# Second self-attention of a decoder kernel: scores one quad ahead, another order of work in a turn

### What is the reference?

```python
def _L1_attn_ref(x, w_qkv, w_out):
    B, S, E = x.shape
    H, D = 16, E // 16
    qkv = x @ w_qkv
    q, k, v = jnp.split(qkv, 3, axis=-1)
    q, k, v = q.reshape(B, H, S, D), k.reshape(B, H, S, D), v.reshape(B, H, S, D)
    qk = jnp.einsum('bhqd,bhkd->bhqk', q, k) / D ** 0.5
    causal = jnp.where(jnp.tril(jnp.ones((S, S), dtype=bool)), 1.0, -10000.0)
    attn = jax.nn.softmax(qk + causal, axis=-1)
    o = jnp.einsum('bhqk,bhkd->bhqd', attn, v).reshape(B, S, E)
    return o @ w_out
# x = _layernorm(x + _L1_attn_ref(x, ...))
```

### What was edited?

The scores of a quad are computed one turn earlier, and the minima with them. A turn of TensorE begins with the back transposes. ScalarE takes the exponentials in two pairs, with the second pair's copy of the quad before and the copy of projected rows between them, and `sums_out` stands at the end. Block transposes of VectorE come behind the minima, the order of projections becomes queries, keys, values, the transposes of rows come a turn earlier, and the parts of the normalisation are spread over turns.

```diff
 # TensorE
             def row_transposes(b):
                 pe.wait_ge(*FFN0("x_ready", 1 if b == 0 else 2))
-                if b:
-                    pe.wait_ge(*G("v_ready", b))
...
             def outputs_back(k):
-                n = k + 2
-                b, j = n // 4, n % 4
+                b, j = (k + 2) // 4, (k + 2) % 4
                 pe.wait_ge(*G("ot_ready", k + 1))
-                if b + 1 < BATCH:
-                    pe.wait_ge(*G(("xT_ready", "k_copied", "q_copied", "v_copied")[j], b + 2))
-                elif j == 0 and n < NQUADS:
+                if k:
+                    pe.wait_ge(*G("o_ready", k))
+                if j == 0 and b + 1 < BATCH:
+                    pe.wait_ge(*G("xT_ready", b + 2))
+                if j == 0 and b >= 2:
+                    pe.wait_ge(*G("y_ready", b - 1))
+                if j == 1 and b < BATCH:
                     pe.wait_ge(*G("v_ready", b + 1))
-                elif k:
-                    pe.wait_ge(*G("o_ready", k))
-                    if n == NQUADS:
-                        pe.wait_ge(*G("y_ready", BATCH - 1))
+                if j >= 2 and b + 1 < BATCH:
+                    pe.wait_ge(*G(("k_copied", "v_copied")[j - 2], b + 2))
...
             row_transposes(0)
-            keys(0, 0)
-            queries(0, 0)
-            values(0, 0)
+            queries(0)
+            pe.wait_ge(*G("q_copied", 1))
+            keys(0)
+            pe.wait_ge(*G("k_copied", 1))
+            values(0)
+            pe.wait_ge(*G("v_copied", 1))
+            row_transposes(1)
+            scores(0)
             for k in range(NQUADS + 2):
                 b, j = k // 4, k % 4
-                if k < NQUADS:
-                    scores(k)
+                if k >= 2:
+                    outputs_back(k - 2)
+                if k + 1 < NQUADS:
+                    scores(k + 1)
                 if 1 <= k <= NQUADS:
                     probabilities_T(k - 1, 1)
-                if j == 0 and b < BATCH:
-                    values_T(b)
-                if b + 1 < BATCH:
-                    if j == 0:
-                        row_transposes(b + 1)
-                    if j == 1:
-                        keys(b + 1, k)
-                    if j == 2:
-                        queries(b + 1, k)
-                    if j == 3:
-                        values(b + 1, k)
+                if k == 0:
+                    pe.wait_ge(*G("xT_ready", 2))
+                if k == 1:
+                    pe.wait_ge(*G("v_ready", 1))
+                if k >= 2:
+                    pe.wait_ge(*G("o_ready", k - 1))
+                if b + 1 < BATCH and j < 3:
+                    (queries, keys, values)[j](b + 1)
+                if b + 2 < BATCH and j == 3:
+                    row_transposes(b + 2)
                 if 1 <= k <= NQUADS:
                     outputs(k - 1)
-                if k >= 2:
-                    outputs_back(k - 2)
                 if k < NQUADS:
                     probabilities_T(k, 0)
+                if j == 0 and b < BATCH:
+                    if b + 1 < BATCH:
+                        pe.wait_ge(*G("q_copied", b + 2))
+                    values_T(b)
                 if j == 3 and 1 <= b < BATCH:
+                    if b + 2 < BATCH:
+                        pe.wait_ge(*G("xT_ready", b + 3))
                     project(b - 1, k - 1)
 # ScalarE
             xT_out(0)
-            for n in range(3):
+            for n in (1, 0, 2):
                 rows_out(0, n)
+            xT_out(1)
+            act.wait_ge(*G("zeroed", 1))
             for k in range(NQUADS + 1):
                 b, j = k // 4, k % 4
+                if k < NQUADS:
+                    exponential(k, 0)
+                    exponential(k, 1)
                 if k >= 1:
                     tall_out(k - 1, 1)
-                if j == 0 and b < BATCH:
-                    act.wait_ge(*G("zeroed", 1))
-                    values_out(b)
+                if b + 1 < BATCH and j < 3:
+                    rows_out(b + 1, (1, 0, 2)[j])
+                if b + 2 < BATCH and j == 3:
+                    xT_out(b + 2)
                 if k < NQUADS:
-                    exponential(k, 0)
-                if b + 1 < BATCH:
-                    if j == 0:
-                        xT_out(b + 1)
-                    else:
-                        rows_out(b + 1, j - 1)
-                if k < NQUADS:
-                    exponential(k, 1)
+                    exponential(k, 2)
+                    exponential(k, 3)
+                    tall_out(k, 0)
                 if k >= 1:
                     sums_out(k - 1)
-                if k < NQUADS:
-                    exponential(k, 2)
-                    tall_out(k, 0)
-                    exponential(k, 3)
+                if j == 0 and b < BATCH:
+                    values_out(b)
 # VectorE
+            for g in range(4):
+                maxima(0, g)
             for k in range(NQUADS + 2):
                 b, j = k // 4, k % 4
-                if k < NQUADS:
-                    maxima(k)
+                if j == 0 and b >= 2:
+                    sum_rows(b - 2)
                 if k >= 2:
                     normalise_quad(k - 2)
+                if k + 1 < NQUADS:
+                    for g in range(4):
+                        maxima(k + 1, g)
+                if b + 1 < BATCH and j < 3:
+                    (query_blocks, key_blocks, value_blocks)[j](b + 1)
                 if j == 1 and b >= 1:
                     step(blocks_T(g_tok, g_ob))
                 if j == 2 and b >= 1:
                     heads_in_place(b - 1)
-                if b + 1 < BATCH:
-                    if j == 1:
-                        key_blocks(b + 1)
-                    if j == 2:
-                        query_blocks(b + 1)
-                    if j == 3:
-                        value_blocks(b + 1)
-                if j == 3 and b >= 1:
-                    sum_rows(b - 1)
-                    norm_part(0, (2 * b - 2, 2 * b - 1), step)
-                    norm_part(1, (2 * b - 2, 2 * b - 1), step)
-                if j == 0 and b >= 2:
-                    for part in range(2, 7):
+                if b >= 2:
+                    for part in ((0, 1), (2, 3), (4, 5), (6,))[j]:
                         norm_part(part, (2 * b - 4, 2 * b - 3), step, G["x_ready"])
             heads_in_place(BATCH - 1)
...
+            for part in (4, 5, 6):
+                norm_part(part, (TILES - 4, TILES - 3), step, G["x_ready"])
             context_kv()
             sum_rows(BATCH - 1)
```

More of the change, by code:

```diff
@@ L937, in row_transposes, with queries, keys, values @@
                 last.then_inc(G["xT_psum"], 1)
-            def keys(b, k):
+            def queries(b):
                 pe.wait_ge(*G("xT_ready", b + 1))
-                if k >= 2:
-                    pe.wait_ge(*G("o_ready", k - 2))
+                tokens_out(bank[FREE_BANK], g_xT, W1, 0).then_inc(G["q_psum"], 1)
+            def keys(b):
                 tokens_out(bank[FREE_BANK], g_xT, W1, DIM).then_inc(G["k_psum"], 1)
[L945 to L954, removed]
+            def values(b):
                 tokens_out(bank[FREE_BANK], g_xT, W1, 2 * DIM).then_inc(G["v_psum"], 1)
@@ L959, in values_T @@
                 pe.wait_ge(*G("v_blocks", b + 1))
-                if b == 0:
-                    pe.wait_ge(*G("v_copied", 1))
-                else:
-                    pe.wait_ge(*G("y_ready", b - 1)) if b >= 2 else pe.wait_ge(*G("o_ready", 2))
                 for st in range(2):
@@ L1891, in self1_in, with maxima @@
                 last.then_inc(G["zeroed"], 1)
+                query_blocks(0)
                 key_blocks(0)
-                query_blocks(0)
                 value_blocks(0)
             combine(S, MOE0, step, 1, self1_in)
-            def maxima(k):
+            def maxima(k, g):
                 dve.wait_ge(*G("s_psum", k + 1))
[L1900 to L1906, removed]
+                if k >= 2 and g % 2 == 0:
+                    dve.wait_ge(*G("pT_psum", 2 * k - 3 + g // 2))
+                for i in range(2):
+                    last = V.tensor_tensor_reduce(g_probs[k % 2][g][:, i * SEQ:(i + 1) * SEQ], bank[WIDE_BANK + g][:, i * SEQ:(i + 1) * SEQ],
+                                                  g_mask[:, i, :], 1.0, 3e38, ALU.add, ALU.min, g_max[:, k % 2, g, i:i + 1])
+                last.then_inc(G["max_ready"], 1)
             def normalise_quad(k):
```

### What did one profiled run look like?

The page is one execution under the profiler, slowest core; times in us unless marked ns, Lnnn a source line. Parts: engine busy times, 40 slices in busy tenths (PEclk is TensorE's granted clock), DMA queues, the critical chain, the costliest instruction groups (busy, mean ns, idle before and its releaser), DMA issues.

```text
span 1088.6 us, 17298 instructions
## 1 busy us (share of the span) xinstructions
PE 784.6 (72%) x4739; PEld 540.9 (50%) x4741; DVE 585.6 (54%) x2057; ACT 451.6 (41%) x1122; POOL 125.4 (12%) x128
## 2 busy tenths in 40 slices
PE   5897677768658999923688874778869617999950
PEld 3665445447556777712456543344444413666630
DVE  3557433545514666648657768756778231322338
ACT  1888433333113444400487860857667301111100
POOL 1210011100460000046000000000000041000023
PEclk9999789867888999966699996888695657999985
DMA  9930090000155556633000002800000012111012
GB/s 304 361 131 2 29 431 3 0 1 1 58 192 152 183 183 184 184 99 97 1 2 1 2 1 103 361 0 0 0 1 1 0 57 69 39 48 48 25 53 87
DMA packets 65411, 95.11 MB, mean 87 GB/s; under 512 B 7632, under 2 KB 59216, under 8 KB 63824
## 3 DMA queue, kind: packets, MB, share of 16 engines
q1 hardware_dynamic: 60752, 81.89, 21.9%
q0 software_dynamic: 4608, 12.59, 3.6%
HBM read 55.66 MB, written 38.80 MB: 87 GB/s over the span
## 4 chain that ended last, share of the span: by engine, by line
PE 52%; DVE 17%; ACT 12%; issue 11%; POOL 5%; DMA 3%; ACTq 0%; DVEq 0%; SPq 0%; POOLq 0%
PE psum L781 12%; PE psum L797 8%; PE psum L494 5%; POOL sorted_x L2145 4%; ACT expert_in L1372 3%; PE psum L992 3%; PE psum L907 3%; PE psum L771 3%; PE psum L486 3%; PE psum L788 2%; PE psum L919 2%; PE psum L563 2%; PE psum L478 1%; DVE y_acc L1810 1%; PE psum L883 1%
## 5 line engine op out<-in xcount | busy, mean ns | idle before, releaser
L781 PE MATMUL psum<-expert_in,work 128*128 x576 | 148.8, 388 | 1.1 <-issue 1.0
L1276 ACT ACTIVATE work<-psum 128x256 f32<-128x256 f32 x120 | 46.2, 385 | 150.0 <-PE psum L771 149.8
L797 PE MATMUL psum<-expert_out,work 128*128 x384 | 105.5, 387 | 0.9 <-DVE work L1790 0.7
L781 PEld LDWEIGHTS psum<-expert_in,work 128*128 128x128 f32 x576 | 86.4, 194 | 38.4 <-issue 37.6
L771 PE MATMUL psum<-const,work 128*128 128x128 f32 x240 | 48.2, 285 | 48.0 <-DMA work<-sorted_x 36.5
L2156 POOL DMA_INDIRECT work<-sorted_y,pos x48 | 46.3, 965 | 315.0 <-DMA sorted_y<-work 301.0
L1775 DVE TENSOR_TENSOR work<-work,psum 128x512 f32<-128x512 f32 x24 | 16.5, 688 | 113.9 <-ACT work L1283 113.9
L1447 ACT ACTIVATE work<-psum,work 128x256 f32<-128x256 f32 x128 | 71.1, 564 | 8.6 <-DVE work L1981 7.9
L1283 ACT ACTIVATE work<-psum 128x64 f32<-128x64 f32 (+1 forms) x120 | 35.9, 299 | 87.5 <-PE psum L781 83.2
L797 PEld LDWEIGHTS psum<-expert_out,work 128*128 128x128 f32 x384 | 63.4, 190 | 7.7 <-issue 2.2
L771 PEld LDWEIGHTS psum<-const,work 128*128 128x128 f32 x240 | 32.1, 144 | 67.7 <-DMA work<-sorted_x 37.7
(11 more groups left out here) (237 smaller groups left out, 1554.4 us busy)
## 6 DMA issues: line engine op xcount, KB each, us to landing
expert_in<-in_expert_in SPq DMA_DIRECT2D x8, 2048.0 KB, 14.6
sorted_x<-zeros SPq DMA_DIRECT2D x15, 1024.0 KB, 11.3
work<-sorted_x SPq DMA_DIRECT2D x120, 128.0 KB, 2.1
sorted_y<-work SPq DMA_DIRECT2D x120, 128.0 KB, 1.8
expert_out<-in_expert_out SPq DMA_DIRECT2D x4, 2048.0 KB, 28.0
w_region<-in_L_attn_w_attn SPq DMA_DIRECT2D x1, 768.0 KB, 5.8
x_res<-in_x SPq DMA_DIRECT2D x1, 768.0 KB, 8.1
sorted_x<-x_res,pos POOLq DMA_INDIRECT x48, 2.4
```

Of the source, the lines that this page charges most:

```text
L781: last = mm(dst, xgT[a][:, kc, :], w, start=kc == 0, stop=kc == 1)
L797: last = mm(bank[moe.y_banks[a]][:, 0:DIM], hidT[a][:, n * 128:(n + 1) * 128], w_d[:, bass.ds(e_d, 1), n, :], start=n == 0, stop=n == n_k - 1)
```

### How fast was the old version?

| what | us |
|---|---|
| median of three runs (lowest, highest) | 1098.8 (1096.6, 1100.32) |
| the profiled execution: its time, its span | 1090.45, 1088.6 |
| first score matmul (L980), first minimum (L1904) | 517.1, 526.4 |
| last score matmul, last minimum start | 638.5, 641.4 |
| start of a first pair's transposes (L992), three quads running | 562.43, 569.72, 577.02 |
| start of the values' copy (L1365), 0.65 long, of two batches running | 559.52, 590.20 |
| 548 to 579: PE, DVE, ACT busy of 31.00 | 25.93, 18.81, 25.68 |
| granted TensorE clock, 517 to 548 and 548 to 641 | 0.66, 1.00 |

### What was predicted before the run?

The prediction took a TensorE-ScalarE loop, 7.8 us a turn against 7.30, to bound the second self-attention. Some 4 us over the batches, 2 at the start and about 1 at the end made 7 us slower: 1106 us, range 1096 to 1114.

### Did it help?

Run time went up by 1.4%.

The changed kernel takes 1115.29 us (median of 4 runs, 1114.15 to 1116.91) against 1099.56 us of the kernel before in the same runs (1096.6 to 1102.4). The ratio is 1.0144 with a 95% interval of 1.0114 to 1.0175, so it is about 16 us slower.

A forecast was written before the change was run, and what follows sets the result against it.

The forecast's parts named there:

- The direction: Whole kernel: the change makes it slower, chance 0.68, against 0.17 faster and 0.15 within 0.3%.
- this very loop through the rows: Second self-attention: back transposes through projection, row copy, exponentials and sums copy back again, 8.36 us by rows, taken as 7.8.
- a turn without a projection: Second self-attention: a quad's turn that holds no projection should take about 7.0 us.
- The gap of ScalarE that the change was meant to fill: Second pair's copy waits 1.18 us for TensorE's transposes; two exponentials of the next quad fill it.
- The way to the other side: Rival: loop doesn't close, TensorE's own work, about 6.5 us a turn, sets the pace; 1086 us; faster given 0.17.
- the sum's price for a turn: Second self-attention: a turn taken as 7.8 us, half a microsecond above 7.30.
- The first minimum: Start: scores(0) behind row_transposes(1) puts scores and transposes at the low clock on the path, estimated 2 us.
- some 4 us over the batches: Second self-attention: a batch comes to about 32 us against 30.7, some 4 us slower over the batches.
- the moved normalisation: End: part of a normalisation moves ahead of the context's keys and values, about 1 us.
- a sum of 7: Whole change: the terms of batches, start and end together make the kernel 7 us slower.

### Why it became slower, and why by more than predicted

**The main cause** is a loop between TensorE and ScalarE that the new order closes. Back transposes are the first work of a TensorE turn and wait for the copy of the sums, which is the last copy of a ScalarE turn. That copy in turn comes behind the exponentials that stand behind the copy of projected rows, and the projection stands behind scores and transposes, which wait behind the back transposes. One round takes 7.72 us, where a turn took 7.30 before. (A second way round is as long to within 0.1 us: TensorE's own work from back transposes to the end of the first pair's transposes, 584.04 to 590.33, and then the same two copies of ScalarE, the first of which starts at 590.43. So a shorter row copy alone would gain little.) Breaking the loop at either end takes the whole loss back, to within the intervals (ratios to before 0.9957, 0.9904 to 1.0009, and 1.0007, 0.9965 to 1.0049): with the sums copy moved ahead of the fourth exponential the changed kernel took 1099.4 us, with back transposes moved behind the second pair's transposes 1097.1, beside 1096.5 of the kernel before; the changed kernel had taken 1115.3, and 1114.0 when it was run again. In the traces the self-attention took 147.8 us before, 166.6 and 164.8 in the changed kernel, 150.5 and 146.0 in the two kernels with the loop broken. Both keep the scores one quad ahead: that neither costs nor gains anything that these runs can tell.

**The direction and the loop were predicted.** The prediction followed this very loop through the rows and took 7.8 us for a round (7.72 measured) and about 7.0 for a turn without a projection (7.20). The gap of ScalarE that the change was meant to fill, 1.18 us, was filled with exponentials at one end and came back as a wait of 1.04 us at the other, as TensorE itself was late. The way to the other side that it named, a turn set by TensorE's own work at about 6.5 us, didn't come about; with the sums copy moved earlier it did in three turns, at 6.08 to 6.35 us.

**The step that failed is the sum's price for a turn.** It took all turns at the full clock, as the rows of before had it, and came to 7 us in all and 1106 us; measured were 15.7 us and 1115.29, just outside the range's end at 1114. In the first trace of the changed kernel five turns and the last interval fell to a mean clock of 0.75 to 0.83. Against the same places at 1.00 in other runs with the same order of work they are 1.7, 1.7, 1.0, 1.6, 1.7 and 0.9 us longer, or 8.5 of the 17.3 us that the 15 intervals grew by. In the second trace four falls cost 6.6 us. Without them the self-attention is 10.3 us longer than before by the first trace and 10.4 by the second, which would have been about 1110 us, inside the range: a smaller miss of the same sum, as the turns at full clock were also priced too low. A wait on TensorE was priced at its own length; in this kernel there was a second price, and it was put at nothing. How much of the measured 15.7 us it makes up is known only roughly: the 10.3 leave about 5, and the kernel before, which shows no fall between back transposes in its one trace, may have some in others.

**What makes the clock fall is not settled.** For the waits as the cause speaks that with transposes that nobody reads put into them the first ten turns ran at 1.00 in both such traces, where the two traces of the changed kernel have five and three slow ones among these ten; with the last batch filled too, the falls cost 1.9 us and the time was 7.1 us lower, 1106.9 against 1114.0, but with overlapping ranges, and one filled turn still fell to 0.79. Against it speaks that with only the first three batches filled the falls came in the last one, two of them in turns that ran at 1.00 in the changed kernel, and cost 6.9 us, so that nothing was gained; and that with back transposes moved later TensorE's matmuls waited up to 1.8 us at a time and no turn fell. In the middle of a fall, from 577.5 to 579.5, the granted clock was 0.50; the eight matmuls of the projection there took 3.31 us, and 1.89 one turn later at 1.00. The Trainium skill, TensorE: Matmul & The Clock Gate, section "The HAM clock gate (the 'warmup' mystery)", has the array at 1.2 GHz by default and at 2.4 GHz while activity holds it there. The traces agree on the two levels.

**The other terms.** To compare them, count up to the copy of the last pair of probabilities (647.67 before, 667.76 in the changed kernel), as the back transposes themselves have moved within the turn. The first minimum came 3.4 us later (2 were estimated): the first scores now wait for the second batch's rows, and with the old order of these two steps it came as early as before. From there to the copy the stretch grew by 14.7 us, 7.1 without the falls, where the prediction had "some 4 us over the batches". Behind the copy it grew by 0.7, with the last fall of 0.9 in it, where 1 was estimated for the moved normalisation. Without falls that is the 10.3 us, against a sum of 7.

About 1 us of the 7.1 comes at the end. There the chain of the changed kernel has the output projection of the last batch but one, its residual sum and the back transposes of the last quad but one ahead of the last pair's transposes (L978) and their copy (L1378):

```profile
663.78 1.74 PE psum L494 x8
665.55 0.70 DVE y_acc L1919
666.44 0.41 PE psum L1010 x2
666.85 0.89 PE psum L978 x8
667.76 1.03 ACT expert_in L1378
```

In the kernel before these transposes (L992) and their copy (L1381) came ahead of those back transposes (L1023):

```profile
646.54 1.10 PE psum L992 x8
647.67 1.03 ACT expert_in L1381
649.91 0.38 PE psum L1023 x2
```

From the end of the projection to these transposes the changed kernel takes 1.2 us (665.5 to 666.69 in its timeline), the kernel before 0.2 (646.36 to 646.54); no run tried this wait alone.

### What carries over to other kernels?

When two engines work in program order, follow the loop from a step on one engine through the other and back to the same step one turn later: its sum bounds the turn, whatever the busy times are. A step that frees the other engine (here a copy of 0.37 us) belongs as early in its engine's turn as its input allows, and the step that waits for it as late as its reader allows. Where a new order makes TensorE wait in every turn, leave room in the range for the clock too, and not only for the wait: here falls cost 6.6 and 8.5 us in two traces of one kernel, and what brings them on stayed open.

### What did the runs show of the hardware that was not expected?

The clock fell without any long pause. Between the first and the last back transposes of the changed kernel the longest wait of TensorE's matmuls was 1.64 us, against 1.3 in the same stretch before; it was busy for 6.29 of 7.72 us in a turn at full clock; before the change it was busy for 6.36 of 7.30, and no turn of its trace fell. The length of the wait doesn't tell the two apart, as with back transposes moved later the longest was 1.8 us and no turn fell. The same program fell in different turns in each of its traces, and the kernel before, whose times ran from 1086.4 to 1107.06 us in one set of runs, was fastest at a mean clock of 0.856 and slowest at 0.823: on this one core the time of one kernel spreads, with its clock, by more than the change costs.

The regular gap was no lack of buffers. The Trainium skill, Perfetto Trace Analysis, section "Optimization Strategy", says that a gap that repeats on the engine that should be busy can mean too little SBUF or PSUM, and to look for the semaphore that ends it. The second holds here and the first doesn't: the 1.43 us ahead of the back transposes went away, in the turns with a projection, when one copy or two transposes changed places, with the same buffers.
